# A macaron layer on one core: each group's first two exponential chunks stand beside the last two score chunks of the group behind it

### What does this kernel compute?

```python
def attn(x, w_attn, b_attn, w_proj, b_proj):
    q, k, v = split(x @ w_attn + b_attn, 3)        # 16 heads of width 8
    s = einsum('bhqd,bhkd->bhqk', q, k) / sqrt(8)
    p = softmax(where(causal, s, -inf))
    return einsum('bhqk,bhkd->bhqd', p, v) @ w_proj + b_proj

def ffn(x, W1, b1, W2, b2, scale):                 # gelu is the exact one
    h = gelu(x @ W1.T + scale * (x @ m1.T) + b1)   # m1, m2: outer products of
    return h @ W2.T + scale * (h @ m2.T) + b2      # tokens 1 to 16 of x

x = x + 0.5 * ffn(layernorm(x), ...)
x = x + attn(layernorm(x), ...)
x = x + 0.5 * ffn(layernorm(x), ...)
```

### What was edited?

E0 and E1 of a group now stand beside S8 and S9 of the group behind it (step t + 1), and E2 to E9 beside S0 to S7 of step t + 2. ScalarE's exponentials follow the same order, and before the first four chunks overwrite a half of PT they wait only for V0 and V1 of the group that used it (the new semaphore pv_first). E0 and E1 of the first group stand ahead of step 2, and step 1 of batch 0 has none beside its scores. The copy of the maxima (max_rows) keeps its place, after three score chunks, and so does M on TensorE. SyncE's order is unchanged.

```diff
--- before.py
+++ after.py
@@ -207,6 +207,7 @@
         p_masked = sem("p_masked")
         vst_ok = sem("vst_ok")
         vst_set = sem("vst_set")
+        pv_first = sem("pv_first")
         pv_done = sem("pv_done")
         y_evac = sem("y_evac")
         yq_done = sem("yq_done")
@@ -268,6 +269,10 @@
 
             g, s = hh % 2, hh // 2
             return buf[HALF * g:HALF * g + n, j, s, :]
+
+        def e_step(b, j, c):
+
+            return (back(b, j, 2), c + 2) if c < 8 else (back(b, j, 1), c - 8)
 
         def p_at(hh, kblk):
 
@@ -698,8 +703,9 @@
             def exps(b, j, chunks):
                 t = 4 * b + j
 
-                need(act, pv_done, t - 1)
                 for c in chunks:
+                    if c in (0, 4):
+                        need(act, pv_done if c else pv_first, t - 1)
                     act.wait_ge(e_done, E_CHUNKS * t + c + 1)
                     act.activation(PT[:, j % 2, c * 512:(c + 1) * 512], e_bank(j, c), ACT.Exp
                                    ).then_inc(exp_done, 1)
@@ -744,14 +750,16 @@
 
             def attention(b, steps=range(QUADS)):
                 for j in steps:
-                    for n, step, args in ((2, exps, (range(0, 4),)), (1, max_rows, ()), (2, exps, (range(4, 6),)),
-                                          (QUADS, proj_rows, ()), (2, exps, (range(6, 10),)), (3, y_out, ())):
+                    for n, step, args in ((2, exps, (range(2, 6),)), (1, max_rows, ()), (2, exps, (range(6, 8),)),
+                                          (QUADS, proj_rows, ()), (2, exps, (range(8, 10),)), (1, exps, (range(0, 2),)),
+                                          (3, y_out, ())):
                         at = back(b, j, n)
                         if step is proj_rows:
                             if at and j == QUADS - 1:
                                 step(at[0])
                         elif at and not (step is y_out and at[1] % 2 == 0):
                             step(*at, *args)
+            exps(0, 0, range(0, 2))
             attention(0, [2, 3])
             with act.Fori(1, B) as b:
                 attention(b)
@@ -892,7 +900,7 @@
                 w = (i + 1) * P
                 return pe.matmul(dst, rows_of(qb, hh, j, ROWS)[:, i * P:w], rows_of(kb, hh, j, ROWS)[:, 0:w])
 
-            def scores(s_at, e_at, c):
+            def scores(s_at, c, e_at, ec):
 
                 wide = 512 if c < 4 else 384 if c < 8 else 256
                 if s_at:
@@ -906,26 +914,26 @@
                 if e_at:
                     b2, j2 = e_at
                     t = 4 * b2 + j2
-                    if c == 0:
+                    if ec == 0:
                         pe.wait_ge(m_in[j2], 32 * (b2 + 1))
 
-                    need(pe, exp_done, E_CHUNKS * t + c - (1 if j2 % 2 == 0 and c < 2 else 2))
+                    need(pe, exp_done, E_CHUNKS * t + ec - (1 if j2 % 2 == 0 and ec < 2 else 2))
 
                     def e_part(hh, kblk):
                         off, w = p_at(hh, kblk)
-                        off -= c * 512
-                        return pe.matmul(e_bank(j2, c)[:, off:off + w],
+                        off -= ec * 512
+                        return pe.matmul(e_bank(j2, ec)[:, off:off + w],
                                          rows_of(kb, hh, j2, ROWS + 3)[:, kblk * P:(kblk + 1) * P],
                                          rows_of(qb, hh, j2, ROWS + 3)[:, kblk * P:])
 
-                    across = c % 4 ^ 1 if c < 8 else c - 8 ^ 1
-                    last = e_part(across, c // 4)
-                    if c < 4:
+                    across = ec % 4 ^ 1 if ec < 8 else ec - 8 ^ 1
+                    last = e_part(across, ec // 4)
+                    if ec < 4:
                         last.then_inc(e_done, 1)
                 if s_at and c >= 4:
                     s_tile(bank[:, wide:512], c % 4 if c < 8 else c - 6, s_at[1], 0 if c < 8 else 1).then_inc(s_done, 1)
-                if e_at and c >= 4:
-                    e_part(across if c < 8 else across + 2, 3 if c < 8 else 2).then_inc(e_done, 1)
+                if e_at and ec >= 4:
+                    e_part(across if ec < 8 else across + 2, 3 if ec < 8 else 2).then_inc(e_done, 1)
 
             def max_transposes(b, j):
                 t = 4 * b + j
@@ -951,6 +959,8 @@
                     last = pe.matmul(y_ps[32 * hh:32 * hh + 32, lo:hi], v_st[:, j % 2, kblk, hh, :],
                                      PT[:, j % 2, off + lo:off + hi], start=(n == 0 and j % 2 == 0),
                                      stop=(kblk == NT - 1 and j % 2 == 1))
+                if n == 1:
+                    last.then_inc(pv_first, 1)
                 if kblk == NT - 1:
                     last.then_inc(pv_done, 1)
 
@@ -989,13 +999,17 @@
                 for n in range(2):
                     pe.matmul(PS[:, bank, :], ident_b[:, :], view(ident_b[:, :], [[0, NT], [1, P]]))
 
+            FIRST_LATE = (0, 1)
+
             def attention(b, steps=range(QUADS), between={}):
                 for j in steps:
                     for what in STEPS[j]:
                         at, part = back(b, j, later(what)), what.rstrip("0123456789")
                         if part == "S":
-                            if at or back(b, j, 2):
-                                scores(at, back(b, j, 2), int(what[1:]))
+                            c = int(what[1:])
+                            e_at, ec = (None, 0) if isinstance(b, int) and (b, j) == FIRST_LATE else e_step(b, j, c)
+                            if at or e_at:
+                                scores(at, c, e_at, ec)
                             if (j, what) in between:
                                 between[j, what]()
                             continue
@@ -1025,32 +1039,34 @@
             up(0, B - 1, (0, 1, 2))
             v(B - 3)
             up(0, B - 1, (3,))
-            scores((0, 0), None, 0)
+            scores((0, 0), 0, None, 0)
...
             attention(0, [1], {(1, "S0"): lambda: warm(4), (1, "S1"): lambda: warm(4), (1, "S2"): lambda: warm(4),
                                (1, "S3"): lambda: warm(4), (1, "S4"): lambda: transposes(1, B - 1),
                                (1, "S5"): lambda: warm(4), (1, "S6"): lambda: q(B - 1), (1, "S7"): lambda: warm(4),
                                (1, "S8"): lambda: k(B - 1), (1, "S9"): lambda: warm(4)})
 
             pe.wait_ge(qk_evac, 4 * B)
+            for ec in range(2):
+                scores(None, 0, (0, 0), ec)
             attention(0, [2], {(2, "S0"): lambda: warm(7), (2, "S1"): lambda: v(B - 1),
                                (2, "S7"): lambda: warm(7, True), (2, "S9"): lambda: warm(7, True)})
             pe.wait_ge(v_ok, B)
```

More of the change, by code:

```diff
@@ L1027, in _ @@
             up(0, B - 1, (3,))
-            scores((0, 0), None, 0)
+            scores((0, 0), 0, None, 0)
             pe.wait_ge(qk_evac, 4 * (B - 2))
-            scores((0, 0), None, 1)
+            scores((0, 0), 1, None, 0)
             down(0, B - 1, (0,))
             pe.wait_ge(v_ok, B - 2)
-            scores((0, 0), None, 2)
+            scores((0, 0), 2, None, 0)
             down(0, B - 1, (1,))
-            scores((0, 0), None, 3)
+            scores((0, 0), 3, None, 0)
             down(0, B - 1, (2,))
-            scores((0, 0), None, 4)
-            scores((0, 0), None, 5)
+            scores((0, 0), 4, None, 0)
+            scores((0, 0), 5, None, 0)
             down(0, B - 1, (3,))
-            scores((0, 0), None, 6)
+            scores((0, 0), 6, None, 0)
             transposes(1, B - 2)
             q(B - 2)
-            scores((0, 0), None, 7)
+            scores((0, 0), 7, None, 0)
             k(B - 2)
-            scores((0, 0), None, 8)
+            scores((0, 0), 8, None, 0)
             v(B - 2)
-            scores((0, 0), None, 9)
+            scores((0, 0), 9, None, 0)
             attention(0, [1], {(1, "S0"): lambda: warm(4), (1, "S1"): lambda: warm(4), (1, "S2"): lambda: warm(4),
```

### What does the profiler show before the change?

How to read it: one execution, slowest core, us unless ns; L and a number is a source line. 1 busy time by engine, 2 the same in 40 slices (tenths; PEclk the granted TensorE clock), 3 DMA queues, 4 the chain that set the end, 5 groups by cost and what they waited for, 6 DMA issues and landing times.

```text
span 230.1 us, 6004 instructions
## 1 busy us (share of the span) xinstructions
PE 205.6 (89%) x1754; PEld 106.5 (46%) x1754; DVE 194.6 (85%) x776; ACT 144.1 (63%) x255; POOL 106.3 (46%) x211
## 2 busy tenths in 40 slices
PE   0598999998997899989999998999998999999993
PEld 0557668465333233333443333533334334479763
DVE  5889969758987999999999999999999998837611
ACT  2253463632249788878678878687787796840540
POOL 3544325192383776967354446244532687303000
PEclk9999999999999999999999999999999999999998
DMA  6642206558044202661122022012200024102411
GB/s 191 164 184 93 94 0 213 175 155 280 3 140 140 71 20 63 200 199 51 37 68 71 2 71 69 14 59 69 69 2 2 4 95 124 63 0 70 116 46 46
DMA packets 21055, 20.33 MB, mean 88 GB/s; under 512 B 2086, under 2 KB 19884, under 8 KB 21036
## 3 DMA queue, kind: packets, MB, share of 16 engines
q1 hardware_dynamic: 20208, 19.57, 26.8%
q10 hardware_dynamic: 828, 0.53, 0.8%
HBM read 12.52 MB, written 7.37 MB: 86 GB/s over the span
## 4 chain that ended last, share of the span: by engine, by line
PE 64%; DVE 19%; issue 6%; ACT 4%; POOL 4%; DMA 2%; DVEq 0%; SPq 0%; POOLq 0%; ACTq 0%
PE PS L951 13%; PE PS L893 11%; PE PS L841 11%; PE PS L819 10%; DVE PS L1206 8%; PE PS L917 5%; DVE nmax L1206 3%; PE PS L807 2%; DMA x_sb<-in_L_attn_x 2%; PE PS L976 2%; POOL PT L606 2%; PE PS L935 2%; PE PS L855 1%; DVE xn L1114 1%; PE PS L863 1%
## 5 line engine op out<-in xcount | busy, mean ns | idle before, releaser
L1206 DVE CUSTOM_DVE_ANT_0 PS<-PS,causal 128x512 f32<-128x512 f32 (+3 forms) x256 | 116.4, 530 | 6.0 <-PE PS L893 4.9
L704 ACT ACTIVATE PT<-PS 128x512 f32<-128x512 f32 x160 | 87.0, 596 | 17.5 <-PE PS L917 15.8
L606 POOL TENSOR_SCALAR_AFFINE_SELECT PT<-PT 128x512 f32<-128x512 f32 x64 | 39.4, 635 | 45.1 <-ACT PT L704 44.7
L893 PE MATMUL PS<-kb,qb 48*128 48x512 bf16 (+3 forms) x256 | 54.2, 301 | 4.9 <-DVE nmax L1206 3.4
L917 PE MATMUL PS<-qb,kb 51*128 51x128 bf16 (+3 forms) x256 | 52.7, 301 | 0.3 <-ACT PT L704 0.2
L951 PE MATMUL PS<-PT,v_st 128*32 128x256 f32 (+2 forms) x640 | 50.3, 390 | 2.0 <-ACT yT_raw L739 1.7
L893 PEld LDWEIGHTS PS<-kb,qb 48*128 48x128 bf16 x256 | 18.1, 94 | 44.3 <-DVE nmax L1206 28.0
L1206 DVE DVE_READ_ACCUMULATOR2_ANT nmax<- 128x1 f32 x256 | 37.0, 144 | 0.0
L518 POOL TENSOR_TENSOR rstd<-var_eps,mhalf 128x4 f32<-128x4 f32 x12 | 12.8, 1070 | 40.3 <-DVE var_eps L1104 40.2
L841 PE MATMUL PS<-w2e,hT 128*128 128x128 f32 x256 | 31.2, 276 | 0.0
L841 PEld LDWEIGHTS PS<-w2e,hT 128*128 128x128 f32 x256 | 30.2, 192 | 2.1 <-issue 2.0
(11 more groups left out here) (94 smaller groups left out, 204.2 us busy)
## 6 DMA issues: line engine op xcount, KB each, us to landing
even_bc<-even_rows SPq DMA_DIRECT2D x8, 512.0 KB, 3.6
qb<-q_rows SPq DMA_DIRECT2D x32, 96.0 KB, 2.3
kb<-k_rows SPq DMA_DIRECT2D x32, 96.0 KB, 2.4
q_rows<-qp SPq DMA_DIRECT2D x4, 384.0 KB, 2.9
k_rows<-kp SPq DMA_DIRECT2D x4, 384.0 KB, 2.7
x_sb<-in_L_attn_x SPq DMA_DIRECT2D x4, 256.0 KB, 5.5
q_rows<-qp SPq DMA_DIRECT2D x4, 256.0 KB, 3.1
k_rows<-kp SPq DMA_DIRECT2D x4, 256.0 KB, 3.0
```

The costliest lines, as they stand in the source:

```text
L606: pool.affine_select(out=part, in_=part, compare_op=ALU.is_ge, fill=0.0, base=0, pattern=[[0, 4], [1, P]], channel_multiplier=-1).then_inc ...
L704: act.activation(PT[:, j % 2, c * 512:(c + 1) * 512], e_bank(j, c), ACT.Exp).then_inc(exp_done, 1)
L893: return pe.matmul(dst, rows_of(qb, hh, j, ROWS)[:, i * P:w], rows_of(kb, hh, j, ROWS)[:, 0:w])
L1206: return dve.tensor_tensor_reduce(out=src, in0=src, in1=causal[:, T - src.shape[1]:T], scale=-1.0, scalar=-NEG, op0=ALU.add, op1=ALU.min, ...
```

### How fast was the old version?

| what | value |
|---|---|
| time, median of 3 runs | 232.08 us (231.98 to 232.19) |
| the profiled execution: its own time | 231.85 us |
| the profiled execution: span | 230.1 us |
| TensorE busy | 205.6 us (89%) |
| VectorE busy | 194.6 us (85%) |
| ScalarE busy | 144.1 us (63%) |
| GpSimd busy | 106.3 us (46%) |
| chain that ended last | TensorE 64%, VectorE 19%, issue 6% |

### Did it help?

New time over old: 1.0288, so slower.

| kernel | median us | lowest to highest | executions |
|---|---|---|---|
| before | 232.03 | 231.79 to 232.19 | 4 |
| changed | 238.94 | 237.23 to 239.84 | 4 |

The ratio is 1.0288 with a 95% interval of 1.0256 to 1.032: 2.9% slower. The changed kernel also spreads over 2.6 us, where the kernel before spreads over 0.4 us. The profiled execution of the changed kernel is its fastest (237.23 us, span 235.5 us); the other three ran at a lower mean TensorE clock: 0.985 at 238.44 us, and 0.978 at 239.43 and 239.84 us, against 0.993 in the profiled one.

A forecast was written before the change was run, and what follows sets the result against it. VectorE and TensorE were taken to set the pace together, with 2.07 us of TensorE slack per four steps. Steady-part and tail losses of 3.9 us on 232.1 us gave 236.0 us, range 232.2 to 239.0 us.

The forecast's parts named there:

- E0: A group's first exponential chunk, moved ahead: TensorE was to stand still there 1.06 us in a plain step, awaiting the maxima.
- E1: A group's second exponential chunk, the other of the two moved ahead; the prediction gave it no size of its own.
- The main cause: At the moved E0: in-order TensorE waits for the maxima's DMA, 3.82 us after their transpose against 2.76 us.
- The size of the stall: Plain step: TensorE stands still 1.06 us, step to step 8.25 instead of 7.19 us; 2.5 us per four steps.
- the whole steady part: Over 13 steps of attention: 1.0 to 1.3 us left per four steps, 3.3 to 4.2 us in all.
- The tail: After the last group's maxima: E0 can't start before about 186.1 us in either order; zero to 0.6 us of loss.

### Why was the prediction right in its direction and its mechanism, and short by 3 us?

The forecast was 236.0 us (232.2 to 239.0), slower with a chance of 0.79; measured were 238.94 us against 232.03 us. The time lies at the upper edge of the range, by luck in part: two of the four executions (239.43 and 239.84 us) lie above it.

**The main cause, as forecast.** TensorE stands still for a small DMA. E0 and E1, a group's first two exponential chunks, now stand beside S8 and S9, the last two score chunks, of the step in which the group's row maxima are transposed (M), so E0 needs the maxima in qb within that step. The way from M through ScalarE's copy, two DMA issues and the landing takes 3.82 us, and TensorE reaches that place 2.76 us after M. It runs in order, so it stands still, and the scores that VectorE waits for stand behind. The trace of the changed kernel shows 12 such waits of matmuls, 0.6 to 1.2 us each and 9.1 us in all. Two runs isolate the wait. The new order with its wait taken away (E0 and E1 computed without the maxima) took 231.98 us, a ratio of 0.9996 to the kernel before. The old order with the same wait added, and nothing else, took 240.26 us.

**The size of the stall.** The prediction said that TensorE would stand still for 1.06 us in a plain step, and that M to M would grow from 7.19 to 8.25 us; measured were 0.78 us and 8.10 us (138.18 to 146.28). The first half of S8 (0.28 us) still runs ahead of E0, which the 1.06 us left out. It counted 2.5 us of waits per four steps, with up to 2.07 us absorbed, and 1.0 to 1.3 us left. The waits of one such stretch are 0.80, 0.59 and 0.78 us, 2.17 us in all, and four steps grew by 1.06 us, from 31.34 to 32.40 us. The other 1.1 us came back in two of the four steps: the one with the output projection has no wait and took 8.59 instead of 9.12 us, M to M, and the one with the wait of 0.59 us took 7.53 instead of 7.78 us. For the whole steady part 3.3 to 4.2 us were forecast. With three matmuls whose result is thrown away put ahead of E0 wherever it waits, TensorE kept its full clock in the traced attention, and the 13 steps (74.04 to 177.78 us) took 103.74 us, against 100.46 us before: 3.3 us.

**The tail.** Forecast was a loss of zero to 0.6 us, since the last group's E0 can't come sooner than its maxima. In the changed kernel E0 waited there for 1.19 us, 3.69 us after M, and from the M before to the end of the span 0.1 us was lost. Without the wait the tail would have been a gain: with E0 and E1 computed without the maxima the distance to the kernel before shrank by about 0.6 us there (from 1.81 us at the M of 173.38 to 1.2 us at the end).

**The step that failed: the sum has no term for TensorE's clock.** The prediction priced a stall at its own length. But behind some stalls the granted clock fell from full speed to half. Windows of the changed kernel around the first wait for maxima (which ended at 78.39 us), with the clock third from the end of each row:

```profile
70.00:78.60 8.60, 6.08 (x48) 2.80 (x49) 6.24 (x24) 7.12 (x13) 4.79 (x11) 1.00 0.25 82
78.70:82.10 3.40, 3.40 (x20) 0.54 (x19) 3.18 (x16) 2.17 (x4) 1.47 (x7) 0.50 0.32 94
82.10:88.00 5.90, 5.20 (x68) 2.11 (x66) 5.36 (x27) 4.31 (x9) 4.55 (x6) 1.00 0.17 50
```

Ahead of the fall TensorE was busy for 6.08 of 8.60 us, with a wait of 0.96 us just before it. In its timeline equal pairs of matmuls of 512 columns stand on either side:

```profile
76.61 0.61 PE L1000 MATMUL PS<-ident_b 128*128 128x512 bf16 x2
...
79.10 1.03 PE L1000 MATMUL PS<-ident_b 128*128 128x512 bf16 x2
```

A pair took 0.61 us at 2.4 GHz and 1.03 us at 1.2 GHz. The other executions have the mean clocks 0.985 and 0.978 and are 1.2 to 2.6 us longer. That the idle time in the waits is what lets the clock fall so often is shown by filling them with matmuls: stalls as long (32.38 us for four steps), mean clock 0.997 to 1.0 in all four executions instead of 0.978 to 0.993, and 236.30 us instead of 238.94 us. So the clock is 2.6 us of the loss, most of the 2.9 us that the forecast was short by. These waits are not the only thing that can bring it about: with E0 and E1 computed without the maxima, 2 of 10 executions ran at 0.993, and in the one traced the clock fell behind waits of 0.57 and 0.26 us for VectorE; of the kernel before, 1 of 13 ran at 0.991. The Trainium skill, "TensorE: Matmul & The Clock Gate", section "HAM oscillation — how this bites in real kernels", tells of a kernel whose waits for DMA put TensorE back to the half clock time after time; the trace agrees that it happens behind a wait for a DMA (0.96 us here), though only behind some of them, one to about three times in an execution by the mean clocks.

**A second term was missing: the start of attention.** E0 and E1 of the first group now stand ahead of S0, and the first exponential waits for its table load of 1.28 us, as it did before. With three banks for E chunks, E3 then waits for 0.44 us for an exponential, and VectorE waits for 1.48 us for scores. In the changed kernel:

```profile
70.27 1.28 ACT L710 ACT_TABLE_LOAD   x1
...
72.21 0.39 PE L925 MATMUL PS<-qb,kb 51*128 51x512 bf16 x1 [0.44 <-ACT PT L710]
...
74.04 0.70 DVE L1222 CUSTOM_DVE_ANT_0 PS<-PS,causal 128x512 f32<-128x512 f32 x1 [1.48 <-PE PS L901]
```

and in the kernel before, where VectorE waited for 0.65 us:

```profile
72.81 0.70 DVE L1206 CUSTOM_DVE_ANT_0 PS<-PS,causal 128x512 f32<-128x512 f32 x1 [0.65 <-PE PS L893]
```

From the first M to the second took 10.98 us instead of 9.93 us. The new order with its wait taken away has 10.99 us and the old order with the wait added 9.93 us, so this 1.05 us comes from the new order; which of its parts costs it was read from the traces and not isolated by a run. With it and the sizes measured, the sum is 232.1 + 1.05 + 3.3 + 0.1 = 236.5 us, beside 236.30 us measured with the waits filled with matmuls, and with the clock's 2.6 us 239.1 us, beside 238.94 us. The forecast had 3.9 us for the steady part and the tail, which measured 3.4 us; that hides half of the missing 1.05 us, and is luck. The new order without the wait is no slower than the kernel before although it has this loss: its tail gives back 0.6 us, and where the rest comes back isn't settled, since its one trace has a stretch at half clock.

### What carries over to other kernels?

Before work is moved ahead, follow the longest path to what it needs, including the small DMA at its end, and compare it with the time at which an in-order engine reaches the new place: here 3.82 us against 2.76 us, and everything behind stood still. An idle time that a pipeline partly absorbs has to be priced per cycle of the pipeline (2.17 us of waits cost 1.06 us per four steps), and where TensorE is the engine that waits, a price for its clock comes on top. A wait put by itself into the old order, and the new order with its wait taken away, tell order and latency apart in two runs.

### What was not expected of the hardware?

- TensorE's granted clock fell to half behind waits of about one microsecond and less (0.96 us in the changed kernel), on an engine 86% busy over the span. Each fall seen inside attention lasted about 3.4 us (78.7 to 82.1 us here) and made the execution about 1 us longer: 237.23 us with one, against 236.30 us with the waits filled.
- Useless matmuls in an unavoidable wait made the kernel 2.6 us faster and its times six times as steady (a spread of 0.4 us instead of 2.6 us, over four executions each), although they remove none of the wait.
- The kernel before also has rare executions of this kind: one of 13 took 233.38 us at a mean clock of 0.991, the others 231.82 to 232.25 us at 0.997 to 1.0.
